# Depthwise 3x3 convolution on one core: the load paired with the store of two tiles back, and a fifth output buffer

### What is the reference?

```python
# x: (32, 384, 56, 56) float32, weight: (384, 1, 3, 3) float32
def round_to_fixed(x):                      # to the grid of 2^-16
    delta, bound = 2.0 ** -16, 2.0 ** 15
    return clip(floor(x / delta) * delta, -bound, bound - 1)

def round_power_of_2(w):
    shift = clip(round(log2(abs(w) + 1e-45)), -14, 0)
    return sign(w) * exp2(shift)

out = conv_general_dilated(round_to_fixed(x), round_power_of_2(weight), strides (1, 1),
                           padding ((1, 1), (1, 1)), feature_group_count=384, NCHW)
```

### What was edited?

SyncE now takes 130 steps. In step s it waits until `lo` of tile s is made and loads tile s+8, as before; then it waits for the evictions of tile s-2 and stores that tile. The last two steps only store. There are five output buffers in place of four. The conditions on which each transfer waits, other than its place in SyncE's order, stay as they were.

```diff
-XB, HB, LB, OB = 8, 4, 4, 4
-MOVE = 1
+XB, HB, LB, OB = 8, 4, 4, 5
+BEHIND = 2
 EVERY, AT = 5, 4
-assert TILES % MOVE == 0 and MOVE < XB and MOVE < OB and JOIN * GROUP <= 512 // (PRODUCTS // 2)
+assert JOIN * GROUP <= 512 // (PRODUCTS // 2)
...
             for t in range(XB):
                 load(t)
-            for first in range(0, TILES, MOVE):
-                for t in range(first, first + MOVE):
-                    if t + XB < TILES:
-
-                        sp.wait_ge(lo_made, t + 1)
-                        load(t + XB)
-                for t in range(first, first + MOVE):
-                    store(t)
+            for step in range(TILES + BEHIND):
+                t = step + XB
+                if t < TILES:
+
+                    sp.wait_ge(lo_made, t - XB + 1)
+                    load(t)
+                if step >= BEHIND:
+                    store(step - BEHIND)
```

### What did one profiled run look like?

One profiled execution on the slowest core, in us unless ns is written; L12 is line 12 of the kernel. 1 busy time (PEld: TensorE's weight loads), 2 busy tenths in 40 slices (PEclk: granted clock), 3 DMA queues, 4 the chain that ended last, 5 costly groups with the idle time before them and its releaser, 6 DMA issues.

```text
span 792.7 us, 9037 instructions
## 1 busy us (share of the span) xinstructions
PE 620.3 (78%) x3584; PEld 336.1 (42%) x3584; DVE 747.0 (94%) x523; ACT 704.2 (89%) x538; POOL 0.2 (0%) x4
## 2 busy tenths in 40 slices
PE   3786788788788787788797787798787687787786
PEld 1343444444444444444444344354444344344343
DVE  8899999999999999999999999999999899899992
ACT  3896999999999989989989889989999899899885
POOL 0000000000000000000000000000000000000000
PEclk9998999999999999999999999999999999999999
DMA  9799999999999999999999999999999999999976
GB/s 367 293 373 400 364 380 407 418 423 420 422 423 423 422 422 424 424 424 421 423 424 424 422 423 423 425 419 422 421 426 415 414 420 415 416 413 422 415 303 257
DMA packets 37157, 320.96 MB, mean 405 GB/s; under 512 B 4204, under 2 KB 4348, under 8 KB 4348
## 3 DMA queue, kind: packets, MB, share of 16 engines
q1 hardware_dynamic: 36948, 320.34, 98.1%
q10 hardware_dynamic: 168, 0.06, 0.0%
HBM read 160.34 MB, written 160.04 MB: 404 GB/s over the span
## 4 chain that ended last, share of the span: by engine, by line
DMA 40%; DVE 26%; ACT 21%; issue 9%; PE 3%; ACTq 0%
DMA out_rows<-ob 40%; DVE xb L237 12%; ACT lo L142 10%; DVE hi L230 6%; ACT ob L150 6%; DVE xb L219 4%; PE sums L289 3%; ACT bands L157 2%; ACT xb L134 2%; DVE lo L244 2%; PE band_ps L273 1%; DMA ones<-ones_rows 1%; DVE wd L211 0%; ACTq L163 0%; DVE wa L203 0%
## 5 line engine op out<-in xcount | busy, mean ns | idle before, releaser
L289 PE MATMUL sums<-hi,bands 128*128 128x407 f16 x1536 | 524.9, 342 | 152.2 <-ACT ob L150 89.5
L289 PE MATMUL sums<-lo,bands 128*128 128x407 f16 x1536 | 524.1, 341 | 0.0
L150 ACT ACTIVATE ob<-sums 128x1221 f32<-128x1221 f32 x256 | 305.6, 1195 | 61.1 <-DMA out_rows<-ob 43.4
L237 DVE SCALAR_TENSOR_TENSOR xb<-hi,xb 128x2444 f32<-128x2444 f16 x128 | 345.3, 2698 | 0.0
L142 ACT ACTIVATE lo<-xb 128x2444 f16<-128x2444 f32 x128 | 287.3, 2246 | 9.7 <-DVE xb L237 9.6
L289 PEld LDWEIGHTS sums<-hi,bands 128*128 128x128 f16 x1536 | 151.5, 99 | 311.3 <-ACT ob L150 127.6
L230 DVE TENSOR_SCALAR hi<-xb 128x2444 f16<-128x2444 f32 x128 | 182.7, 1428 | 24.2 <-ACT xb L134 24.1
L289 PEld LDWEIGHTS sums<-lo,bands 128*128 128x128 f16 x1536 | 151.4, 99 | 103.0 <-issue 6.4
L219 DVE TENSOR_SCALAR xb<-xb 128x2444 f32<-128x2444 f32 x103 | 146.9, 1427 | 0.4 <-DMA xb<-x_rows 0.4
L157 ACT ACTIVATE bands<-band_ps 128x768 f16<-128x768 f32 x128 | 105.2, 822 | 11.1 <-PE band_ps L273 11.1
L244 DVE TENSOR_SCALAR lo<-lo 128x2444 f16<-128x2444 f16 x128 | 101.3, 792 | 4.7 <-ACT lo L142 4.7
(11 more groups left out here) (8 smaller groups left out, 2.7 us busy)
## 6 DMA issues: line engine op xcount, KB each, us to landing
xb<-x_rows SPq DMA_DIRECT2D x128, 1222.0 KB, 20.7
out_rows<-ob SPq DMA_DIRECT2D x128, 1221.0 KB, 18.4
w<-w_rows SPq DMA_DIRECT2D x1, 108.0 KB
ones<-ones_rows ACTq DMA_DIRECT2D x1, 54.0 KB
spread<-spread_rows ACTq DMA_DIRECT2D x1, 2.2 KB
```

The costliest lines, as they stand in the source:

```text
L150: nc.scalar.activation(ob[:, t % OB, :].rearrange("p (c n) -> p c n", c=CH)[:, :, h * HALF:(h + 1) * HALF], sums[:, h, :, 0:HALF], ACT.Cop ...
L237: nc.vector.scalar_tensor_tensor(x, hi[:, t % HB, :], -TO_HALF_GRID, x, ALU.add, ALU.subtract).then_inc(rest_ready, 1)
L289: last = nc.tensor.matmul(sums[:, h, c, 0:HALF], band, parts[k][:, first:first + HALF], start=(side == 0 and k == 0), stop=(side == 1 and ...
```

### What were the times without the change?

| What | Value |
|---|---|
| Time, median of 3 runs | 790.36 us |
| Time of the profiled execution | 794.51 us |
| Its span | 792.7 us |
| VectorE (DVE) busy | 747.0 us, 94% |
| ScalarE (ACT) busy | 704.2 us, 89% |
| TensorE (PE) busy | 620.3 us, 78% |
| Moved by DMA | 320.96 MB, mean 405 GB/s |
| Load, store: median from issue to landing | 20.7 us, 18.4 us |
| Share of the last chain: DMA, DVE, ACT | 40%, 26%, 21% |

### What did the forecast say?

From 160 us on transfers were taken to bind, at 421 to 422 GB/s. Gains of 3 us (extra load early), 3 us (compute further on at the end) and 1 us (better rate) made 7 us less: 783.5 us, range 776 to 790.

### Did it help?

New time over old: 0.9948, so faster.

The changed kernel takes 785.96 us (median of 5 runs, 785.76 to 787.48), against 790.39 us for the kernel before beside it (790.19 to 791.31). The ratio is 0.9948, 95% interval 0.9937 to 0.9959: 3 to 5 us less. The profiled execution of after took 785.76 us (span 784.0 us) and that of before 794.51 us, so the traces lie 8.7 us apart, twice what the timed runs do.

A forecast was written before the change was run, and what follows sets the result against it.

The forecast's parts named there:

- the first term: From 20 to 40 us, running at only 293 GB/s, the extra load is moved: 3 us gained.
- The third term: From 40 to 100 us, a deeper queue may raise the 380 GB/s rate: up to 6 us, 1 counted.
- The half tile from the fifth buffer: When the last loads land, compute engines are half a tile further on; the last 50 us go by compute: 3 us gained.
- its way to a slower time: Over the 500 us that transfers bind, rate 1% lower costs 5 us; loads delay stores 3 us: 793 us; slower chance 0.10.
- The risk named: Over the 500 us that transfers bind, the deeper queue runs 1% below 421 GB/s, costing 5 us.

The follow-up runs named there:

- the early loads: Kernel before with the new order for 24 steps, one step without a load, then the old order; four output buffers: 786.04 us against 790.98 us.

### Why was the prediction right, and which of its terms was not?

Forecast were 783.5 us and a range of 776 to 790 us; measured were 785.96 us, 4.4 us less than before instead of 6.9. The sum had three terms: 3 us for the extra load moved in a slack stretch near the start, 3 us because the fifth buffer would let the compute engines be half a tile further on when the last loads land, and 1 us for a better rate from 40 to 100 us. The direction and the cause behind the first term hold, but that term is about 5 us and not 3. The other two are nothing. So the time lies in the range partly by luck: one term was too small, and two were counted that did not come.

**The main cause is the hole in the transfers near the start.** Before, the DMA engines moved 10 GB/s from 30 to 35 us: all loads issued had landed, and the next stood in SyncE's order behind the first store. Now the load comes before the store and the same 5 us run at 409 GB/s. From 160 us on the transfers run at 421 to 423 GB/s with the DMA share full, and fall behind until ScalarE has to stop for its stores, and VectorE with it; before, that was from 240 us on, and not from 160 us, as the prediction had it. So work moved early is time saved later: from 240 to 740 us VectorE was busy 486.2 us instead of 478.3. With the new order for only the first 24 steps, four output buffers, and the old order for the rest, the kernel took 786.04 us against 790.98 us beside it, ratio 0.9934 (0.9909 to 0.9959). That is the whole gain, within the interval, and it is won by about 165 us.

No run filled the hole and left the rest of those 24 steps alone, but the traces tell the two apart. By 40 us the changed kernel has moved 15.3 MB and the kernel before 13.2 MB. From 40 to 160 us the four kernels with the new order, throughout or for the early steps, with four or five buffers, ran at 395 to 399 GB/s. The old order ran at 391 and 394 GB/s in two traces of the kernel before, and at 399 GB/s both with five and with three buffers. So what the new order gains for certain is the 2.1 MB before 40 us, 4.9 us at 423 GB/s, and the times with the old order for the rest say 5 us. The prediction counted the bytes of one extra load, 1.25 MB. What was gained is the whole time in which the DMA engines had had nothing to move, 5 us. The third term has no support: from 40 to 100 us the rate was 379 GB/s after and 380 before.

**The half tile from the fifth buffer did not come.** The prediction took the 6 us by which a store may now land later and subtracted 3 us for the extra load. What counts is all that is queued once both transfers of a turn are issued, which is the landing time of the later of the two. Before, that was the load: 21.6 us from 440 to 740 us. Now it is the store: 24.9 us. The queue is 3.3 us longer, and one load more has been issued, which is 3.0 us of transfer. At a given turn the same bytes have landed as before, to 0.3 us, so the compute engines are no further on relative to the transfers. At the landing of the last load they are even further back: 31.2 us of computing were left, against 26.1 us before. The same account for the other kernels, with landing times from 440 to 740 us and times as ratio to before:

| Order and buffers | Later transfer lands in | Compute further on by the account | ScalarE first waits for an output buffer | Ratio measured, in us |
|---|---|---|---|---|
| old, 3 | 15.2 us | 15.2 - 21.6 = -6.4 us | 100 to 160 us | 1.0065, 5.1 slower |
| old, 4 (before) | 21.6 us | 0 | 240 to 300 us | 1 |
| old, 5 | 27.8 us | +6.2 us | 380 to 440 us | 0.9991, 0.7 faster |
| new, 4 | 18.8 us | 18.8 - 21.6 - 3.0 = -5.8 us | 240 to 300 us | 1.0018, 1.4 slower |
| new, 5 (the change) | 24.9 us | 24.9 - 21.6 - 3.0 = +0.3 us | 300 to 380 us | 0.9948, 4.1 faster |
| early steps new, 4 | 21.3 us | -0.3 us | 300 to 380 us | 0.9934, 5.2 faster |
| early steps new, 5 | 27.7 us | +6.1 us | after 440 us | 0.9934, 5.2 faster |

The account was made from these runs and not tested on a further one. It leaves out the gain at the start, so the rows with the new order are to be held against each other. The new order throughout with four buffers shows both sides: 5 us gained at the start, and 1.0018/0.9934 = 0.85%, 6.6 us, lost by keeping the extra load ahead of the stores (5.5 us by the account). The fifth buffer gives that back: 0.9948/1.0018 is 0.70%, 5.5 us (6.1 by the account). So in the change the buffer is needed, and yet all it does is pay for the load that stands ahead of each store. The prediction had this as half of its way to a slower time, loads that delay each store by 3 us and eat the fifth buffer's gain, and there it was right.

**Why a fifth buffer adds little where that load is not there.** Alone it took 790.18 us against 790.98 us (ratio 0.9991, 0.9976 to 1.0005), and on top of the early loads 785.38 us, at the same ratio 0.9934 as without it; the intervals leave room for up to 2 us. The lead of 6 us needs a queue of 28 us, and that queue is not emptied by the end: the last store landed 6.8 us after its issue with five buffers, with the old order or the early loads, and 4.4 us after it with four. With the early loads, ScalarE came to tile 100 5.8 us earlier in the trace with five buffers than in that with four (602.6 against 608.4 us), and to the last eviction 3.8 us earlier. Another 2.4 us of that went into the last store. Which wait takes the 2 us between was not isolated.

**The risk named did not come.** The prediction feared a rate 1% lower with the deeper queue. With stores in flight for 24.4 us the rate from 240 to 740 us was 423 GB/s, against 421 before.

### What carries over to other kernels?

Where transfers bind for most of the run, look first for stretches near the start in which the DMA engines have nothing queued: a load that stands in program order behind a store that can't go yet leaves one. To judge buffers and order, count the bytes issued by a given turn less the bytes still queued behind the later transfer; a deeper queue in both is no progress. A hole is worth the time for which nothing was queued, not the bytes of the one transfer moved into it. In these runs a buffer beyond what lets the queue drain by the end bought an earlier last computation and a later last store.

### What was not expected of the hardware?

- The rate between 100 and 160 us differs at a DMA share of 1.01 in all traces: 402 GB/s in the trace of before and 405 when it was profiled again, 412 and 410 with the old order and five or three buffers, and 418 to 420 with the new order. So DMA engines that look full moved anything from 402 to 420 GB/s. The new order had the lower rate before that, from 40 to 100 us: 371 to 379 GB/s against 380 to 388. The median store took 13.2 us in the trace of before and 13.5 us in that of after, the median load 15.7 and 12.1 us, so the queue was not deeper. Why the rates differ is open.
- With more than one store queued and no load, the rate was far below 423 GB/s: with the fifth buffer alone it was 242 GB/s at a DMA share of 0.58 from 765 to 770 us, while the stores issued from 760 us on took 6.8 to 13.8 us to land. The share is the mean of 16 DMA engines, so some may have had nothing left while others were behind; no run here tells them apart.
- The Trainium skill, "DMA: Bandwidth & Descriptors", section Queues, rings and completion order, has each DMA engine take the descriptors of one ring in order. The landing times agree: before, the load issued 0.39 us behind the store takes 2.1 us longer (21.4 against 19.3 us), and with the order turned round the store takes longer (24.9 against 23.4 us from 440 to 740 us).
